# Rebuilding the complex linear recurrence of a four-layer stack: halves, a new square root, gated output weights

### Which function is being tuned?

```python
def _L3_attn_ref(x, W_in, b_in, W_gx, b_gx, W_ga, b_ga, a_real, a_imag, W_out, b_out):
    xh = x @ W_in + b_in
    gate_x = sigmoid(block_diag_linear(xh, W_gx, b_gx))
    gate_a = sigmoid(block_diag_linear(xh, W_ga, b_ga))
    log_a_re = -8.0 * gate_a * softplus(a_real)
    log_a_im = a_imag * gate_a
    a    = exp(complex(log_a_re, log_a_im))
    a_sq = exp(complex(2.0 * log_a_re, 2.0 * log_a_im))
    xr, xi = split(xh, 2, axis=-1)
    xc = complex(xr, xi) * gate_x
    xc = sqrt(1.0 - a_sq) * xc
    h = linear_scan(a, xc)                 # h[t] = a[t] h[t-1] + xc[t]
    return concatenate([h.real, h.imag], axis=-1) @ W_out + b_out
# around it, in the fourth layer:
h = layernorm(x) * (1 + ca) + sa
x = x + ga * _L3_attn_ref(h, ...)
h = layernorm(x) * (1 + cb) + sb
x = x + gb * _L3_ffn_ref(h, ...)
```

### What does the change do?

The function of the fourth layer's recurrence is written anew; the rest of the kernel is as it was.

- Input and gate projections are computed, kept and passed on in halves of 512 tokens. ScalarE keeps the real part of the inputs, VectorE the imaginary part.
- The small exponential for the decay constants comes first on ScalarE.
- The output weights and the bias are multiplied by the layer's gate row, and bias times gate is added to x, before the recurrence's large instructions; the tiles at the end then take one addition each, and the scaling of a tile is issued after the next tile's addition.
- Cosines come from half-angle sines: cos a = 1 - 2 sin²(a/2), with squares on ScalarE.
- With z = 1 - a² and s = |z| + Re z, the root of z is (s + i Im z) / sqrt(2 s). The inputs are multiplied by s and by Im z, and the sums by exp(-0.5 ln(2 s)), which ScalarE computes. Before, the root's real part was a square root and its imaginary part needed a reciprocal on VectorE.
- GpSimd multiplies the two parts of the inputs by their gate, as before, and does none of its former three later products.

```diff
@@ GpSimd
-            pool.wait_ge(gated_act, 2)
-            TT(xh[:, 0, :], xh[:, 0, :], gx[:], ALU.mult)
-            TT(xh[:, 1, :], xh[:, 1, :], gx[:], ALU.mult).then_inc(from_pool, 1)
-
-            pool.wait_ge(from_pool, 1)
-            pool.wait_ge(rooted, 2)
-            TT(g1[:], xh[:, 1, :], sr[:], ALU.mult).then_inc(from_pool, 1)
-            pool.wait_ge(waved, 4)
-            pool.wait_ge(from_dve, 1)
-            TT(g2[:], yr[:], sin1[:], ALU.mult).then_inc(from_pool, 1)
-            pool.wait_ge(from_dve, 2)
-            TT(g1[:], f1[:], sin1[:], ALU.mult).then_inc(from_pool, 1)
+            pool.wait_ge(gx_done, 2)
+            pool.tensor_tensor(xh[:, 0, :], xh[:, 0, :], gx[:], ALU.mult).then_inc(mixed, 1)
+            pool.tensor_tensor(xh[:, 1, :], xh[:, 1, :], gx[:], ALU.mult).then_inc(mixed, 1)
@@ TensorE
-            for m in range(KT):
-                for n in range(CHUNKS):
+            for n in range(CHUNKS):
+                for m in range(KT):
...
-            pe.wait_ge(kept, KT)
             for g in (1, 0):
                 for n in range(CHUNKS):
+                    pe.wait_ge(first_kept, n + 1)
+                    pe.wait_ge(second_kept, n + 1)
...
-                last.then_inc(gates, 1)
-            pe.wait_ge(out_loaded, 32)
+                    last.then_inc(gates, 1)
+            pe.wait_ge(gated, 2)
             pe.wait_ge(ready, 2)
             for i in range(TILES):
+                if i >= 4:
+                    pe.wait_ge(added, i - 3)
...
-                if i >= 1:
-                    norm.turn(pe, i - 1, turn_banks)
-            norm.turn(pe, TILES - 1, turn_banks)
+                if i >= 2:
+                    norm.turn(pe, i - 2, turn_banks)
+            for i in range(TILES - 2, TILES):
+                norm.turn(pe, i, turn_banks)
@@ ScalarE
+            act.wait_ge(c_ready, 1)
+            act.activation(c[:, 2:3], c[:, 1:2], ACT.Exp, scale=-1.0).then_inc(a_exp, 1)
+            for n in range(CHUNKS):
+                act.wait_ge(projected, KT * n + 1)
+                act.activation(xh[:, 0, half_of(n)], ps[:, 2 * n, :], ACT.Identity, bias=cols[:, 0:1]).then_inc(first_kept, 1)
+            for n in range(CHUNKS):
+                act.wait_ge(gates, n + 1)
+                act.activation(ga[:, half_of(n)], ps[:, 6 + n, :], ACT.Sigmoid, bias=cols[:, 3:4]).then_inc(ga_done, 1)
+            for n in range(CHUNKS):
+                act.wait_ge(gates, CHUNKS + n + 1)
+                act.activation(gx[:, half_of(n)], ps[:, 4 + n, :], ACT.Sigmoid, bias=cols[:, 2:3]).then_inc(gx_done, 1)
             act.wait_ge(c_ready, 2)
+            act.wait_ge(ga_done, 2)
             act.activation(r2[:], ga[:], ACT.Exp, scale=c[:, 8:9]).then_inc(decayed, 1)
             act.activation(r1[:], ga[:], ACT.Exp, scale=c[:, 9:10]).then_inc(decayed, 1)
+            act.wait_ge(angle, 1)
+            act.activation(half[:], f2[:], ACT.Sin, scale=0.5 * TURN).then_inc(waved, 1)
+            act.activation(sin2[:], f2[:], ACT.Sin, scale=TURN).then_inc(waved, 1)
+            act.wait_ge(waved, 1)
+            act.activation(half[:], half[:], ACT.Square).then_inc(waved, 1)
+            act.wait_ge(angle, 2)
+            act.activation(sin1[:], phi[:], ACT.Sin, scale=TURN).then_inc(waved, 1)
+            act.activation(cos1[:], phi[:], ACT.Sin, scale=0.5 * TURN).then_inc(waved, 1)
             act.wait_ge(z_done, 1)
             act.activation(m1[:], zr[:], ACT.Square).then_inc(squared, 1)
             act.wait_ge(z_done, 2)
             act.activation(m2[:], zi[:], ACT.Square).then_inc(squared, 1)
+            act.wait_ge(waved, 5)
+            act.activation(cos1[:], cos1[:], ACT.Square).then_inc(waved, 1)
+            act.wait_ge(waved, 6)
+            act.activation(cos1[:], cos1[:], ACT.Copy, scale=-2.0, bias=1.0).then_inc(waved, 1)
+            act.wait_ge(summed, 1)
             act.activation(m2[:], m1[:], ACT.Sqrt).then_inc(rooted, 1)
+            act.wait_ge(k_done, 1)
+            act.activation(w[:], whole[:], ACT.Ln, scale=2.0).then_inc(w_done, 1)
+            act.wait_ge(w_done, 1)
+            act.activation(w[:], w[:], ACT.Exp, scale=-0.5).then_inc(w_done, 1)
@@ VectorE
+            def keep_second(n):
+                dve.wait_ge(projected, KT * n + 2)
+                TS(xh[:, 1, half_of(n)], ps[:, 2 * n + 1, :], cols[:, 1:2], None, ALU.add).then_inc(second_kept, 1)
...
+            keep_second(0)
...
+            keep_second(1)
+            dve.wait_ge(out_loaded, 32)
+            gate3 = core.gate[:, 0:1, :]
+            TT(w_out[:], w_out[:], gate3.to_broadcast([P, KT, D]), ALU.mult).then_inc(gated, 1)
+            after(TT(b_out[:], b_out[:], core.gate[:, 0, :], ALU.mult))
+            TT(x[:], x[:], b_out[:].rearrange("p (a n) -> p a n", a=1).to_broadcast([P, TILES, D]), ALU.add).then_inc(gated, 1)
+
+            for n in range(CHUNKS):
+                at = half_of(n)
+                dve.wait_ge(ga_done, n + 1)
+                TS(m1[:, at], ga[:, at], c[:, 11:12], None, ALU.mult).then_inc(step, 1)
+                done[0] += 1
+                after(TS(turns[:, at], ga[:, at], c[:, 10:11], None, ALU.mult))
+                after(TS(whole[:, at], turns[:, at], ROUND, -ROUND, ALU.add, ALU.add))
+            last = TT(f2[:], turns[:], whole[:], ALU.subtract)
+            last.then_inc(angle, 1)
+
             dve.wait_ge(keep_done, 4)
             after(dve.tensor_tensor_scan(phi[:], keep[:], m1[:], 0.0, ALU.mult, ALU.add))
...
+            after(TT(ph3, ph3, base[:, 0:FRAMES].rearrange("p (f a) -> p f a", a=1).to_broadcast([P, FRAMES, FRAME]),
+                     ALU.add))
+            after(TS(whole[:], phi[:], ROUND, -ROUND, ALU.add, ALU.add))
+            TT(phi[:], phi[:], whole[:], ALU.subtract).then_inc(angle, 1)
+
+            dve.wait_ge(waved, 3)
             dve.wait_ge(decayed, 1)
+            after(STT(out=zr[:], in0=half[:], scalar=-0.5, in1=r2[:], op0=ALU.add, op1=ALU.mult))
+            TS(zr[:], zr[:], 2.0, 1.0, ALU.mult, ALU.add).then_inc(z_done, 1)
             STT(out=zi[:], in0=r2[:], scalar=-1.0, in1=sin2[:], op0=ALU.mult, op1=ALU.mult).then_inc(z_done, 1)
             dve.wait_ge(squared, 2)
+            STT(out=m1[:], in0=m1[:], scalar=1e-30, in1=m2[:], op0=ALU.max, op1=ALU.add).then_inc(summed, 1)
+            dve.wait_ge(z_done, 2)
+            dve.wait_ge(mixed, 2)
+            TT(p2[:], xh[:, 1, :], zi[:], ALU.mult).then_inc(step, 1)
+            done[0] += 1
+            after(TT(yi[:], xh[:, 0, :], zi[:], ALU.mult))
             dve.wait_ge(rooted, 1)
+            TT(whole[:], m2[:], zr[:], ALU.add).then_inc(k_done, 1)
+            dve.wait_ge(k_done, 1)
+            TT(p1[:], xh[:, 0, :], whole[:], ALU.mult).then_inc(step, 1)
+            done[0] += 1
+            after(TT(turns[:], xh[:, 1, :], whole[:], ALU.mult))
+            TT(yr[:], p1[:], p2[:], ALU.subtract).then_inc(step, 1)
+            done[0] += 1
+            after(TT(yi[:], yi[:], turns[:], ALU.add))
+            dve.wait_ge(w_done, 2)
+            TT(yr[:], yr[:], w[:], ALU.mult).then_inc(step, 1)
+            done[0] += 1
+            after(TT(yi[:], yi[:], w[:], ALU.mult))
...
+            dve.wait_ge(gated, 2)
+            for i in range(TILES):
+                dve.wait_ge(outed, i + 1)
+                TT(x[:, i, :], ps[:, i % 4, 0:D], x[:, i, :], ALU.add).then_inc(added, 1)
+                if i >= 1:
+                    norm.scale(dve, i - 1)
+                dve.wait_ge(added, i + 1)
+                norm.stats(dve, i)
+            norm.scale(dve, TILES - 1)
```

More of the change, by code:

```diff
@@ L2226, in recurrence_l3 @@
         r2 = buf("r2")
[L2227 to L2232, removed]
+        turns = buf("turns")
+        whole = buf("whole")
+        f2 = buf("f2")
         keep = buf("keep")
@@ L2239, in recurrence_l3 @@
         ones = buf("ones", (P, FRAMES))
[L2240 to L2243, removed]
+        half = buf("half")
+        sin2 = buf("sin2")
         sin1 = buf("sin1")
         cos1 = buf("cos1")
-        sin2 = buf("sin2")
-        cos2 = buf("cos2")
         zr = buf("zr")
@@ L2251, in recurrence_l3 @@
         m2 = buf("m2")
-        sr = buf("sr")
-        si = buf("si")
+        w = buf("w")
+        p1 = buf("p1")
+        p2 = buf("p2")
+        yr = buf("yr")
+        yi = buf("yi")
+        s1 = buf("s1")
         h = buf("h", (P, KT, TOKENS))
-        gated = buf("gated", (P, 2, D))
         out_loaded = core.sem("r_out_loaded", ctx)
         projected = core.sem("r_projected", ctx)
-        kept = core.sem("r_kept", ctx)
+        first_kept = core.sem("r_first_kept", ctx)
+        second_kept = core.sem("r_second_kept", ctx)
         gates = core.sem("r_gates", ctx)
-        gated_act = core.sem("r_gated_act", ctx)
+        ga_done = core.sem("r_ga_done", ctx)
+        gx_done = core.sem("r_gx_done", ctx)
         step = core.sem("r_step", ctx)
@@ L2266, in recurrence_l3 @@
         waved = core.sem("r_waved", ctx)
+        z_done = core.sem("r_z_done", ctx)
```

(127 more changed lines are left out.)

1 line of the change is left out of this document (removed).

### What did one profiled run look like?

How to read it: one execution, slowest core, us unless ns; L and a number is a source line. 1 busy time by engine, 2 the same in 40 slices (tenths; PEclk the granted TensorE clock), 3 DMA queues, 4 the chain that set the end, 5 groups by cost and what they waited for, 6 DMA issues and landing times. The chain is left out here.

```text
span 1712.8 us, 23749 instructions
## 1 busy us (share of the span) xinstructions
PE 1466.1 (86%) x8010; PEld 1127.1 (66%) x8010; DVE 1026.5 (60%) x2226; ACT 537.6 (31%) x1220; POOL 221.1 (13%) x341
## 2 busy tenths in 40 slices
PE   6999999999999838608999999998989899898026
PEld 4788888888878726404777777776876566685014
DVE  3676666666672431164887878777243478542794
ACT  3333333333320102104444444434021355422401
POOL 1000000000000061362111211112000000000120
PEclk9999999999999775758999999999989999899557
DMA  4000000000000314502000000000210200000000
GB/s 176 13 19 9 9 18 9 18 9 18 0 19 2 145 35 143 199 14 71 22 7 1 28 1 22 0 1 1 93 56 0 83 1 1 13 1 25 0 0 25
DMA packets 17194, 56.10 MB, mean 33 GB/s; under 512 B 3946, under 2 KB 7866, under 8 KB 15968
## 3 DMA queue, kind: packets, MB, share of 16 engines
q1 hardware_dynamic: 10976, 47.96, 8.1%
q0 software_dynamic: 3840, 5.14, 0.9%
q10 hardware_dynamic: 2304, 2.10, 0.4%
HBM read 51.10 MB, written 9.44 MB: 35 GB/s over the span
## 5 line engine op out<-in xcount | busy, mean ns | idle before, releaser
L555 ACT ACTIVATE arena<-acc,nmax 128x128 f32<-128x128 f32 (+7 forms) x128 | 94.8, 741 | 280.0 <-DVE nmax L632 260.0
L477 PE MATMUL acc<-arena,v 128*128 128x128 f32 x1152 | 149.3, 275 | 0.0
L632 DVE TENSOR_REDUCE nmax<-acc 128x1 f32<-128x128 f32 (+7 forms) x128 | 96.8, 756 | 85.7 <-PE acc L456 84.0
L477 PEld LDWEIGHTS acc<-arena,v 128*128 128x128 f32 x1152 | 143.1, 192 | 5.0 <-issue 0.2
L455 PE MATMUL acc<-kt,arena 128*128 128x512 f32 (+3 forms) x384 | 145.2, 487 | 0.0
L180 ACT ACTIVATE ht<-acc,modc 128x128 f32<-128x128 f32 x128 | 49.5, 454 | 276.7 <-PE acc L170 276.2
L1422 PE MATMUL acc<-v,xn 128*128 128x256 f32 x576 | 135.3, 380 | 0.3 <-ACT o L1527 0.3
L1520 ACT ACTIVATE arena<-acc,nmax 128x256 f32<-128x256 f32 (+7 forms) x128 | 94.3, 739 | 109.0 <-DVE nmax L1639 108.5
L1422 PEld LDWEIGHTS acc<-v,xn 128*128 128x128 f32 x576 | 108.3, 190 | 15.8 <-ACT o L1527 0.5
L1392 PE MATMUL acc<-k,wmod 128*128 128x512 f32 (+3 forms) x288 | 109.9, 503 | 4.3 <-ACT arena L1520 2.4
L1639 DVE TENSOR_REDUCE nmax<-acc 128x1 f32<-128x256 f32 (+7 forms) x128 | 95.0, 755 | 29.4 <-PE acc L1393 23.2
(11 more groups left out here) (335 smaller groups left out, 2864.0 us busy)
## 6 DMA issues: line engine op xcount, KB each, us to landing
wexp<-in_l_wexp SPq DMA_DIRECT2D x16, 768.0 KB, 5.3
wmod<-in_wmod SPq DMA_DIRECT2D x4, 1536.0 KB, 7.6
early<-in_l_wqkv SPq DMA_DIRECT2D x14, 385.0 KB, 3.0
wo<-in_l_wo SPq DMA_DIRECT2D x2, 2048.0 KB, 7.9
arena<-in_arena SPq DMA_DIRECT2D x1, 3072.0 KB, 12.8
arena<-in_arena SPq DMA_DIRECT2D x1, 2310.0 KB, 8.6
slots_in<-zero SPq DMA_DIRECT2D x4, 512.0 KB, 13.3
rows<-slots_in ACTq DMA_DIRECT2D x16, 128.0 KB, 2.1
```

Source lines behind the costliest of these rows:

```text
L477: last = pe.matmul(V[:, (i % 4) * P:(i % 4) * P + P], v[b][:, j, :], probs_t[:, s % 2, j, :], start=(j == 0), stop=(j == causal_blocks(i) ...
L555: act.activation(probs[:, s % 2, 0:n], S[s % 2][:, 0:n], ACT.Exp, bias=nmax[:, s % 2:s % 2 + 1], accum_out=rsum[:, s % 2:s % 2 + 1]).then_ ...
L632: dve.tensor_reduce(nmax[:, s % 2:s % 2 + 1], S[s % 2][:, 0:n], AX_X, ALU.max, negate=True).then_inc(maxed, 1)
```

### What were the times without the change?

| what | value |
|---|---|
| time, median of 3 runs | 1716.09 us (1711.8 to 1716.45) |
| time of the profiled execution | 1714.46 us |
| its span | 1712.8 us |
| busy: TensorE, VectorE, ScalarE, GpSimd | 1466.1, 1026.5, 537.6, 221.1 us |
| mean granted TensorE clock | 0.911 of full speed |
| TensorE idle before the output projection (L2333) | 66.5 us, released by VectorE's h (L2485) |
| output projection (L2333), all eight tiles | 12.9 us busy |
| transposes of normalised tiles (L170), 128 in the whole kernel | 28.7 us busy |
| residual and bias addition before the tiles (L693, L695) | 0.42 and 2.29 us |

### What was predicted before the run?

The prediction took VectorE to set the pace where the change acts. Its terms, 14 us before the gate, 5 us in the stretch to h and 5 us in the tail, sum to 24 us, thus 1692 us, range 1684 to 1702 us.

### What happened to the run time?

The changed kernel took 1690.86 us (median of 4 runs, 1686.26 to 1691.32) against 1714.12 us of the kernel before on the same chips (median of 4). The profiled execution took 1686.26 us, the fastest of the four; its span is 1684.6 us.

What follows compares the result with a forecast made beforehand.

Steps and rivals of the forecast that it cites:

- The head, forecast at 14 us: Constants before the decay gate: exponential first on ScalarE and projections in halves take about 14 us off the path.
- forecast near 1584 us: VectorE's first use of the decay gate, after the residual additions pulled forward, expected near 1584 instead of 1598.23.
- The middle, forecast at 5 us: Decay gate to last product of h: 56.5 us falls to about 51 us without the 6.55 us reciprocal, 5 us saved.
- The forecast charged 4.7 us: GpSimd's two input products, 2337 ns each, move into VectorE's scan and cost VectorE nearly all of their 4.7 us.
- The tail, forecast at 5 us: Output tiles at the end: residual and bias added beforehand, normalisation one tile later, some 5 us saved over eight tiles.
- the tile's pace: In the tail, a tile's step falls from 2.73 us towards what TensorE needs, about 2.1 us.
- the 0.67 us wait: In the tail, the 0.67 us wait goes because the normalisation lags by one tile.
- The danger that was named: ScalarE's ordered list with more table loads, and late output weights, hold VectorE up: all 24 us eaten, some 1718 us.

### Why was the prediction right, and where its steps were off?

The forecast was 1692 us, from three terms of 14, 5 and 5 us for three stretches of the recurrence, and the median came to 1690.86 us. The head runs from the recurrence's first constant to VectorE's first large instruction on the decay gate, the middle from there to the end of h, the tail from there to the last block's first product. Counted so, the change took 110.08 us down to 83.51, by 26.6 us: 12.7 in the head, 6.4 in the middle and 7.4 in the tail. The whole times, with a ratio of 0.9858 (0.9834 to 0.9883), give 20 to 28 us. All three terms had the right sign; the tail was mis-sized and its pacing misread. That the time came within 1.2 us is in part luck: by the stretches the head fell short by 1.3 us while middle and tail exceeded their terms by 1.4 and 2.4, and the kernel before had a median of 1716.09 us at the forecast but of 1714.12 in the comparison.

**The main cause.** VectorE's serial list paces the recurrence, and it was shortened in several places; no single edit made the gain. Undone one at a time in the changed kernel, three edits cost 9.1 us over the three stretches (the root with a reciprocal on VectorE again), 6.6 us (the small exponential again behind both gate sigmoids) and 5.8 us (the old tail, with gate, residual and scaling in each tile's step), 21.5 of the 26.6 us. They take a 6.55 us instruction off that list, a 19.50 us wait, and the gating and waiting in each tile's step. In the whole time the three kernels took 1696.21, 1694.63 and 1693.95 us, 5.4, 3.8 and 3.1 us more than the changed kernel's median, in another round of runs and with intervals that overlap its own. So what each edit is worth rests on the stretches, each read from one profiled execution. The remaining 5 us, among halves, half-angle cosines and the three later products taken from GpSimd, were not taken apart by a run.

**The head, forecast at 14 us, was 12.7.** The mechanism held. The gate's first use was forecast near 1584 us of the span and came at 1584.04 instead of 1598.23, but 1.45 of these 14.2 us came from the unchanged layers ahead: the recurrence began at 1569.85 us instead of 1571.30. In the kernel before, moving the exponential alone to the front of ScalarE's list made the head 12.0 us shorter. But it won only 7.2 us over the three stretches (7.6 in the whole time, 1707.51 us against 1715.12), because the gate work then met GpSimd's products, which cost it 3.25 us, and waited 1.65 us for ScalarE. So the forecast's head term is what the stretch shows, not what the edit is worth: the largest edit by the undoing runs was the root, which the forecast had put behind the head.

**The middle, forecast at 5 us, was 6.4.** With the reciprocal and its products back the middle was 9.0 us longer, so the new root alone won more than the whole term. Against it stood the two products of the inputs on GpSimd, which now ran beside VectorE's phase scan. The forecast charged 4.7 us for them, and it came to 4.1: the phase scan took 4.44 us and the 16-column copy 2.14, against 2.28 and 0.18 us when the exponential was put back and the products were over in time. That leaves 1.5 us for all other edits in the middle. One of them can be read in the kernel before, where two of VectorE's sums took 3.24 us instead of 1.23 while GpSimd worked on its later products:

```profile
1632.39 3.24 DVE L2465 TENSOR_TENSOR r_yi<-r_g,r_m 128x1024 f32<-128x1024 f32 x1
...
1642.89 3.24 DVE L2475 TENSOR_TENSOR r_k<-r_m,r_g 128x1024 f32<-128x1024 f32 x1
```

The 4.0 us that these lost are about what the three products cost on VectorE itself, some 3.7 us by an estimate at 1.23 us each. With the two products moved to VectorE the middle was 3.3 us shorter still, 46.84 against 50.15 us, though VectorE then had 2.4 us more work, which filled waits of 2.1 us for ScalarE and brought one of 0.6 us. The engines take turns: a product on GpSimd held VectorE up by 2.06 us, half of 4.1, where VectorE itself takes 1.22 us for it. The Trainium skill, in SBUF — State Buffer, section Who interferes with whom, states that a VectorE instruction with two inputs in SBUF, the on-chip memory, contends with a GpSimd instruction that reads SBUF, and that whichever is issued first blocks the other for the whole instruction. The traces agree: with the old tail put back, the scan started just ahead of the products and took 2.28 us, and the first product then took 3.54 us instead of 2.34.

**The tail, forecast at 5 us, was 7.4.** The step that failed is the tile's pace: 2.1 us was forecast, from TensorE's busy time in the kernel before. It was 1.81 us, and TensorE did not set it. That busy time was a mixture of clocks. Over the tail of the kernel before the granted clock averaged 0.63, at half speed (1.2 GHz) for its first 11 us, and in the changed kernel 0.86, with full speed (2.4 GHz) from 1639 to 1651 us, where the projection of a tile took 1.03 us and its two transposes 0.44. Two windows of each kernel, first before, then changed (busy us and instructions of TensorE, weight loads, VectorE, ScalarE and GpSimd, then the granted clock):

```profile
core 0: us, PE busy (x) PEld busy (x) DVE busy (x) ACT busy (x) POOL busy (x), PEclk, DMA share, GB/s
1654.80:1681.40 26.60, 16.62 (x49) 10.62 (x49) 18.15 (x50) 6.45 (x16) 4.43 (x9) 0.63 0.00 0
1654.80:1666.00 11.20, 8.68 (x21) 5.68 (x22) 8.72 (x21) 1.61 (x4) 1.65 (x3) 0.50 0.00 0
```

```profile
core 0: us, PE busy (x) PEld busy (x) DVE busy (x) ACT busy (x) POOL busy (x), PEclk, DMA share, GB/s
1634.20:1653.40 19.20, 12.55 (x49) 8.51 (x49) 11.51 (x40) 6.44 (x16) 4.45 (x9) 0.86 0.00 0
1639.00:1649.00 10.00, 6.88 (x33) 4.38 (x32) 7.94 (x29) 4.55 (x12) 2.98 (x6) 1.00 0.00 0
```

The pace comes from VectorE and GpSimd: addition, statistics, GpSimd's root and scaling. VectorE's waits in the changed kernel's tail (us in total, times, longest) show it:

```profile
DVE xn L161 <- POOL rstd L155: 2.6, 7, 0.7
DVE x L2488 <- PE acc L2320: 2.6, 2, 2.3
```

Only the first two tiles' additions waited for TensorE; after that VectorE waited for the root alone. The forecast said that the 0.67 us wait for that root goes; lagging the scaling by one tile hid half of it, and 0.33 us stayed in most steps. The product with the gate, 0.45 us of each step before, went too. The old tail was not paced by the clock either: put back, it kept its step of 2.73 us at a full clock. But the new step had the full clock's help, which the forecast did not name: at half speed a projection took 1.91 us and two transposes 0.69 in the kernel before, in a step of 2.73 us with 0.34 us idle, so an estimate is that TensorE would then need some 2.4 us for a tile and set the pace. No run here shows it.

**The danger that was named did not come.** It was that ScalarE's longer list, with more table loads, would hold VectorE up, and that late output weights would stall it. The weights did not: their gating started at 1580.78, as soon as VectorE's half of the inputs was kept. Of waits for ScalarE behind the constants the changed kernel has these two, where the kernel before had one of 1.1 us (us in total, times, longest):

```profile
DVE r_m L2441 <- ACT r_m L2356: 1.1, 1, 1.1
DVE r_whole L2448 <- ACT r_m L2362: 1.0, 1, 1.0
```

ScalarE's list shows why. The logarithm and the exponential have a table load of 1.28 us each, and VectorE has two products and two sums to do meanwhile, so that w is ready at 1611.72 for a product at 1613.08:

```profile
1603.51 1.06 ACT L2360 ACTIVATE r_cos<-r_cos 128x1024 f32<-128x1024 f32 x1
1604.58 1.28 ACT L2362 ACT_TABLE_LOAD   x1
1605.88 1.06 ACT L2362 ACTIVATE r_m<-r_m 128x1024 f32<-128x1024 f32 x1
1606.95 1.28 ACT L2364 ACT_TABLE_LOAD   x1
1608.29 1.06 ACT L2364 ACTIVATE r_w<-r_whole 128x1024 f32<-128x1024 f32 x1
1609.37 1.28 ACT L2366 ACT_TABLE_LOAD   x1
1610.66 1.06 ACT L2366 ACTIVATE r_w<-r_w 128x1024 f32<-128x1024 f32 x1
```

### What carries over to other kernels?

Price an edit by what follows it on the pacing engine, and not only by the wait that it removes: the exponential moved forward took 12 us from the head and was worth 7 over the whole recurrence. Where VectorE paces, a product handed to GpSimd while VectorE has large two-input work can cost more than doing it there: 2.06 us of VectorE's time against 1.22 us here. Give GpSimd work where VectorE waits. Small instructions are no shelter: with the exponential put back, two one-column products of VectorE beside the same two products of GpSimd took 0.50 and 2.26 us instead of 0.16 each. A reciprocal on the pacing engine is worth some algebra, if another engine has time for a logarithm and an exponential while the pacing one works on products that do not need them.

### What did the runs show of the hardware?

- GpSimd's products stall not only large products of VectorE: a one-column product held 2.26 us instead of 0.16, a 16-column copy 2.14 us instead of 0.18, and a 16-column scalar instruction with a single tensor input 2.27 us instead of 0.17.
- A switch of table on ScalarE cost 1.28 us here and nothing beside: the activation before the root's load ended at 1604.57, the load began at 1604.58, and the root began at 1605.88. The Trainium skill, in ScalarE: Activation LUTs, section What ACT_TABLE_LOAD costs, gives about 2.66 us for a switch, with a drain; where the two differ the measurement decides.
- The denser tail was granted the full clock for longer. With 0.5 us of idle time between a tile's work, and 1.4 us ahead of the last two tiles, TensorE stayed at full speed from 1639 to 1651 us. With the old tail it had 1.4 us at every tile and was at full speed from 1637 to 1646 us, then at half, while the step stayed the same. These are two cases; that the idle time is the reason is not shown.
